# One add of 2048 columns for two pairs of images, in place of two adds of 1024

## The edit

The vector engine's add takes two pairs (a group, as the stores have them) in one operation, right after the second pair's multiply; before, it took one pair, one multiply behind. The counter `added` now counts groups, so the stores and ScalarE's wait for a free y slot are restated in groups.

```diff
 # SyncE, store_pieces
-                        at_least(sp, added, i * (SLOTS * PAIRS) + (u * PAIRS + (g + 1) * STORE_PAIRS))
+                        at_least(sp, added, i * (SLOTS * STORES) + (u * STORES + g + 1))
 # ScalarE, pieces
-                            at_least(act, added, i * (SLOTS * PAIRS) + n + 1 - Y_SLOTS)
+                            at_least(act, added, i * (SLOTS * STORES) + (n - Y_SLOTS) // STORE_PAIRS + 1)
 # vector engine, pieces
-                    def add(p):
-                        n = u * PAIRS + p
-
-                        at_least(dve, gated, i * (SLOTS * PAIRS) + n + 1)
-                        tt(x_of(i, u, p), y_sb[:, n % Y_SLOTS, :], x_of(i, u, p), ALU.add).then_inc(added, 1)
+                    def add(g):
+                        n = u * PAIRS + g * STORE_PAIRS
+
+                        at_least(dve, gated, i * (SLOTS * PAIRS) + n + STORE_PAIRS)
+                        pairs = slice(g * STORE_PAIRS, (g + 1) * STORE_PAIRS)
+                        tt(x_of(i, u, pairs), y_sb[:, n % Y_SLOTS:n % Y_SLOTS + STORE_PAIRS, :], x_of(i, u, pairs),
+                           ALU.add).then_inc(added, 1)
 
                     for p in range(PAIRS):
                         gate(p)
-                        if p > 0:
-                            add(p - 1)
+                        if p % STORE_PAIRS == STORE_PAIRS - 1:
+                            add(p // STORE_PAIRS)
                         if more and p == TURN_AFTER:
                             scores_by_pixel(following)
...
-                    add(PAIRS - 1)
```

## What the kernel has to compute

```python
def conv_ref(x, pw_w, pw_b):
    s = cosine_attention(x)            # per pixel: f . colsum, over its norm
    y = einsum('bchw,oc->bohw', x, pw_w) + pw_b
    s_ = cosine_attention(y)
    raise_sp = softmax(s_ - s, axis=0) # over the 16 images
    att_score = sigmoid(s_ * (1.0 + raise_sp))[:, None]
    return y * att_score

x = x + conv_ref(group_norm(x), pw_w, pw_b)
```

## Baseline

| what | value |
|---|---|
| time, median of 3 | 2139.61 us (2137.49 to 2141.33) |
| the profiled execution's own time | 2137.92 us |
| its span | 2136.2 us |
| TensorE matmul busy | 1919.1 us (90%) |
| vector engine busy | 1893.8 us (89%) |
| ScalarE busy | 875.8 us (41%) |
| DMA, mean over the span | 371 GB/s |
| from 1000 to 1400 us: TensorE, vector engine | 395.31 and 379.26 us of 400 |

### One profiled run, no edit

One profiled execution on the slowest core, in us unless ns is written; L12 is line 12 of the kernel. 1 busy time (PEld: TensorE's weight loads), 2 busy tenths in 40 slices (PEclk: granted clock), 3 DMA queues, 4 the chain that ended last, 5 costly groups with the idle time before them and its releaser, 6 DMA issues.

```text
span 2136.2 us, 58158 instructions
## 1 busy us (share of the span) xinstructions
PE 1919.1 (90%) x23628; PEld 1161.6 (54%) x23628; DVE 1893.8 (89%) x1920; ACT 875.8 (41%) x1467; POOL 620.1 (29%) x733
## 2 busy tenths in 40 slices
PE   5777777777778889999999999999999999999997
PEld 5676766766777534444444444444444444444443
DVE  6787877878788599999999999999999999999998
ACT  0110100101101255555555555555555555555554
POOL 6666756667566111111111111111111111111100
PEclk9999999999999899999999999999999999999999
DMA  9999999999999399999999999999999999999985
GB/s 373 398 393 392 399 376 387 383 389 396 376 388 362 133 333 375 337 387 380 391 384 382 389 382 392 378 386 383 380 386 394 384 381 386 384 380 389 383 341 216
DMA packets 209145, 791.99 MB, mean 371 GB/s; under 512 B 16256, under 2 KB 16256, under 8 KB 208896
## 3 DMA queue, kind: packets, MB, share of 16 engines
q0 software_dynamic: 134400, 503.36, 63.5%
q1 hardware_dynamic: 74624, 286.77, 33.1%
HBM read 521.63 MB, written 268.44 MB: 370 GB/s over the span
## 4 chain that ended last, share of the span: by engine, by line
PE 48%; DVE 20%; DMA 15%; issue 10%; POOL 5%; ACT 2%; DVEq 1%; ACTq 0%; POOLq 0%
PE banks L561 26%; PE banks L574 10%; DMA tiles_in<-in_x,run_of_row 10%; DVE turned_or_y L962 7%; PE banks L593 7%; DVE turned_or_y L748 6%; DVE piece_x L968 5%; DMA turned_or_y<-in_x,run_of_row 4%; PE banks L408 4%; POOL tiles_in L346 4%; ACT turned_or_y L702 2%; POOL turned_or_y L346 1%; DVE turned_or_y L946 1%; PE banks L472 1%; DVE turned_or_y L939 1%
## 5 line engine op out<-in xcount | busy, mean ns | idle before, releaser
L561 PE MATMUL banks<-piece_x,conv_w 128*128 128x512 f32 x2024 | 967.2, 600 | 0.9 <-ACT turned_or_y L702 0.9
L702 ACT ACTIVATE turned_or_y<-banks,conv_b 128x512 f32<-128x512 f32 x1024 | 704.0, 688 | 501.7 <-PE banks L561 488.7
L408 PE MATMUL banks<-turned_or_y 128*64 128x65 f32 x15360 | 522.0, 228 | 172.5 <-DVE turned_or_y L748 130.3
L962 DVE TENSOR_TENSOR turned_or_y<-turned_or_y,banks 128x1024 f32<-128x1024 f32 x512 | 614.5, 1211 | 55.0 <-ACT turned_or_y L702 54.8
L968 DVE TENSOR_TENSOR piece_x<-turned_or_y,piece_x 128x1024 f32<-128x1024 f32 x506 | 610.4, 1217 | 0.0
L408 PEld LDWEIGHTS banks<-turned_or_y 128*64 128x64 f32 x15360 | 489.3, 142 | 209.6 <-DVE turned_or_y L748 142.6
L748 DVE STREAM_TRANSPOSE turned_or_y<-tiles_in 128x2048 f32<-128x2048 f32 x180 | 415.2, 2309 | 127.5 <-DMA tiles_in<-in_x,run_of_row 74.2
L364 POOL DMA_DIRECT2D piece_x<-in_x x237 | 166.4, 702 | 1180.2 <-DMA out<-piece_x 1143.3
L561 PEld LDWEIGHTS banks<-piece_x,conv_w 128*128 128x128 f32 x2024 | 343.6, 190 | 299.4 <-issue 176.0
L346 POOL DMA_INDIRECT tiles_in<-in_x,run_of_row x360 | 337.4, 937 | 198.0 <-DVE turned_or_y L748 133.1
L593 PEld LDWEIGHTS banks<-turned_or_y,grams_or_select 128*128 128x128 f16 x2048 | 194.5, 98 | 346.4 <-issue 247.9
(11 more groups left out here) (106 smaller groups left out, 283.2 us busy)
## 6 DMA issues: line engine op xcount, KB each, us to landing
out<-piece_x SPq DMA_DIRECT2D x253, 1024.0 KB, 9.1
piece_x<-in_x POOLq DMA_DIRECT2D x237, 1024.0 KB, 9.7
piece_x<-in_x SPq DMA_DIRECT2D x8, 2048.0 KB, 14.9
tiles_in<-in_x,run_of_row POOLq DMA_INDIRECT x360
tiles_in<-in_x POOLq DMA_DIRECT2D x3, 1024.0 KB, 8.5
out<-tiles_in SPq DMA_DIRECT2D x3, 1024.0 KB, 8.3
turned_or_y<-in_x,run_of_row POOLq DMA_INDIRECT x120
grams_or_select<-in_select SPq DMA_DIRECT2D x1, 1024.0 KB, 9.4
```

The lines of the kernel that those rows point to most:

```text
L408: done = nc.tensor.matmul(gram_ps[h][d * C:(d + 1) * C, :], block[:, 0:C], block, start=first and j == 0, stop=last and j == BLOCKS // 2 - ...
L561: nc.tensor.matmul(y_ps[k], conv_w[:, p, :], x_of(i, u, p)[:, k * BANK:(k + 1) * BANK], start=True, stop=True).then_inc(conv_done, 1)
L702: nc.scalar.activation(y_sb[:, n % Y_SLOTS, k * BANK:(k + 1) * BANK], y_ps[k], ACT.Identity, bias=conv_b[:, p:p + 1], scale=1.0).then_inc( ...
L962: tt(y_sb[:, n % Y_SLOTS, :], y_sb[:, n % Y_SLOTS, :], gate_ps[n % 2], ALU.mult).then_inc(gated, 1)
```

## Forecast, written ahead of the run

The prediction took the loop between TensorE and the vector engine as the bound: minus 0.12, plus 1.14 and about 0.06 us make 1.08 us a piece, 65 us over 60 pieces, about 2204 us. It predicted 2203 us, 2180 to 2217.

## Timing with the edit

The edit cost 3.1% of the run time.

The changed kernel takes 2206.36 us (2202.38 to 2207.3) against 2138.84 us, each the median of four executions, 67.5 us more; the ratio is 1.0311, 95% interval 1.0294 to 1.0327. It lies inside the forecast range, and 3 us above the forecast of 2203 us. The profiled execution took 2205.61 us, with a span of 2203.9 us.

What follows compares the result with a forecast made beforehand.

Steps and rivals of the forecast that it cites:

- a loop between TensorE and the vector engine: Once a piece, TensorE's spread for the next pair 0 waits for pair 6's gate multiply; 21.80 us apart before the change.
- the position of the adds: Between the gate multiplies of pairs 3 and 6, adds 2 to 5 replace 2 to 4: 1.14 us more a piece.
- TensorE ran densely up to the conv of pair 3: In the second pass, TensorE works densely to pair 3's conv, then the vector engine carries the chain to pair 6.
- the gate multiply of pair 3 (multiply 3): With add 0-1 over before multiply 2, it idles till about 1313.82, not starting at 1313.94; the loop loses 0.12 us.
- the saved overhead and the new wait of an add: A 2048-column add saves 0.08 us but waits about 0.11 us for its multiply; about 0.06 us for two dependent adds.
- The other side: Multiply 3 finds its y ready, idle time absorbs the extra add, four 0.08 us savings give about 2120 us; faster 0.08.

## Looking back

### Why the prediction was right

The main cause: the joined adds changed the order of the vector engine's work, so that one more add of 1024 columns, that of pair 5, stands before the gate multiply of pair 6, for which TensorE waits once a piece. This makes the loop that the two engines run once a piece, from TensorE's first gate spread of a piece to that of the next, 22.94 us long in place of 21.80, and 60 pieces x 1.14 us are 68 us; the kernel became 67.5 us slower (2206.36 against 2138.84 us, ratio 1.0311).

- That a loop between TensorE and the vector engine sets the time, and not either engine's busy share: right. TensorE's idle time before the gate spreads rose from 24.2 to 83.9 us over the span, 81.5 of it ended by a gate multiply, while its matmul busy time stayed near 1920 us.
- That the position of the adds matters and their width hardly does: right, and shown from both sides. With the new order but eight adds of 1024 columns a piece, the kernel took 2197.28 us, 57.2 us over the kernel before. With only pairs 4 and 5 added one by one again, and three of four adds still of 2048 columns, it took 2142.37 us, which is the kernel before within the interval (ratio 0.9995 to 1.003). With only pairs 4 and 5 joined it took 2217.59 us. An equal cost of each wide add, or of the moment of each store, would have left three quarters of the loss in the second of these and a quarter of it in the third.
- That before the change TensorE ran densely up to the conv of pair 3, and the vector engine carried the chain from there: off by one pair. In the kernel before, the vector engine's last wait ahead of multiply 6 was the one before multiply 2 (0.89 us), for pair 2's y; from multiply 2 up to multiply 6 it ran without a wait, 12.35 us until TensorE's next start. The gate multiply of pair 3 came 0.12 us later than its y allowed, so only the changed kernel waits for that y. The sum holds all the same, as it was worked from that multiply and counted the 0.12 us.
- That the gate multiply of pair 3 (multiply 3), no longer behind the add of pair 1, would idle for its y and start only 0.12 us earlier in the loop: right. It waits 0.94 us and starts 11.60 us into the loop where it started 11.73 us in before.
- That the saved overhead and the new wait of an add for the multiply just before it cancel nearly: right in kind, a little low in size. The prediction had 0.08 us saved and 0.11 us lost at each wide add, 0.06 us for the two in the loop; the trace has 0.06 saved and 0.12 lost, 0.12 us for the two. That makes 1.14 + 0.12 - 0.12 = 1.14 us a piece instead of the 1.08 us forecast, and with it most of the 3 us between forecast and time.
- The other side, the extra add swallowed by idle time of the vector engine, did not come. The vector engine's idle time lies ahead of multiplies 1 and 3 (0.70 and 0.94 us in the loop shown), where it waits for TensorE and ScalarE (the waits ended by ScalarE before gate multiplies rose from 55 to 98 us), and the extra add lies behind both.

The Trainium skill, "Perfetto Trace Analysis", section on optimizing Scalar/DVE operations, says that grouping into larger operations can help where the engine is saturated, and that breaking operations up may let work complete sooner where the engine isn't saturated but causes bubbles on others. These runs bear out the second half only where the place changes too. The vector engine of the changed kernel was busy for 87% of the span and held up TensorE; taking one of its four joined adds apart, with the second half moved behind the multiply that TensorE waits for, gave back 64 us, while taking all four apart where they stood gave back 9.1 us.

### What to carry to other kernels

Before joining two operations, write down the loop of waits between engines and ask which operations stand in it before and after: an operation that was off the loop, behind the one the other engine waits for, must not come ahead of it. The saving of a wider operation is its overhead alone (here 0.06 us), while the operation that gets in front costs its full step (here 1.14 us) once each round. Where such a join is wanted, a place behind the awaited operation suggests itself; no run here tried pairs 4 and 5 joined behind the multiply of pair 6, and with the other three joins kept the kernel only came back to its old time.

### What the runs showed of the hardware

On the vector engine a multiply of 1024 columns lasts 1.22 us. An add that doesn't need it starts 1.14 us after the multiply's start, 0.08 us before its end. A wide add that waits for it starts 1.24 to 1.26 us after in the changed kernel, and 1.31 to 1.33 us after in the two kernels with joined adds that count single pairs. In these two the wait stands as a record of its own (0.02 us) between the two operations; that this comes of raising the counter by 2 in place of 1 is likely, as the add differs in nothing else, but was not tried by itself. The late start of 0.10 us or more outweighs the 0.06 us that one add of 2048 columns saves against two of 1024, so the joined adds saved no time on the vector engine even where nobody waited for them.
